# Embedding interaction tower: slots of the interaction placed by matmuls with slices of the identity

**Trace summary.** One profiled execution on the slowest core, in us unless ns is written; L12 is line 12 of the kernel. 1 busy time (PEld: TensorE's weight loads), 2 busy tenths in 40 slices (PEclk: granted clock), 3 DMA queues, 4 the chain that ended last, 5 costly groups with the idle time before them and its releaser, 6 DMA issues.

```text
span 123.0 us, 2219 instructions; the slowest of 8 cores (121.6 to 123.0 us)
## 1 busy us (share of the span) xinstructions
PE 96.2 (78%) x737; PEld 63.2 (51%) x737; DVE 75.3 (61%) x202; ACT 66.3 (54%) x198; POOL 81.5 (66%) x119
## 2 busy tenths in 40 slices
PE   0037167999649899769985679989999899879993
PEld 0026014452335577627553625654986775567791
DVE  0499794771764193995279934845787886795011
ACT  3100232115777778971773666199349877686312
POOL 4278888988888998888899888988870004130000
PEclk9999999999995899999999558999999999999999
DMA  2940491000950610001001000110110000000000
GB/s 75 179 159 21 117 334 34 21 21 12 262 216 13 196 25 21 21 21 27 18 14 21 21 21 15 23 21 21 21 24 5 0 3 0 5 0 0 5 0 0
DMA packets 2973, 6.21 MB, mean 50 GB/s; under 512 B 1233, under 2 KB 1490, under 8 KB 2706
## 3 DMA queue, kind: packets, MB, share of 16 engines
q1 hardware_dynamic: 866, 3.60, 8.8%
q0 software_dynamic: 1664, 1.71, 6.6%
q10 hardware_dynamic: 432, 0.76, 2.5%
HBM read 6.06 MB, written 0.00 MB: 49 GB/s over the span
## 4 chain that ended last, share of the span: by engine, by line
PE 47%; DVE 17%; issue 11%; ACT 10%; POOL 7%; DMA 6%; ACTq 0%; POOLq 0%
PE p_c L424 8%; PE p_z L436 8%; PE p_m L460 6%; POOL rows L350 6%; PE p_u L409 5%; DVE zs L1113 4%; PE p_q L393 4%; DMA rows<-table_in,idx 4%; DMA ids_sb<-ids_in 3%; DVE cvar L1079 3%; PE p_m L589 2%; ACT csq L774 2%; DVE rvar L1062 2%; DVE prod L1059 2%; ACT zs L803 2%
## 5 line engine op out<-in xcount | busy, mean ns | idle before, releaser
L350 POOL DMA_INDIRECT rows<-table_in,idx x52 | 51.1, 983 | 12.6 <-issue 9.0
L357 POOL MEMSET spacer<- 128x512 f32 x48 | 26.1, 544 | 0.1
L424 PE MATMUL p_c<-usb,wcg 128*128 128x512 f32 (+1 forms) x36 | 18.9, 622 | 1.8 <-DVE zs L1113 0.7
L1079 DVE TENSOR_REDUCE cvar<-csq 128x16 f32<-128x512 f32 (+1 forms) x18 | 11.2, 624 | 12.0 <-ACT csq L774 11.9
L1087 DVE TENSOR_TENSOR tx<-p_c,crstd 128x512 f32<-128x512 f32 (+1 forms) x18 | 11.3, 630 | 7.3 <-ACT crstd L782 5.8
L409 PE MATMUL p_u<-mix,rows_n 128*128 128x192 f32 (+4 forms) x66 | 12.3, 332 | 4.3 <-DVE rows_n L1070 4.3
L409 PEld LDWEIGHTS p_u<-mix,rows_n 128*128 128x128 f32 x66 | 10.8, 207 | 7.2 <-DVE rows_n L1070 6.1
L759 ACT ACTIVATE usb<-p_u 64x512 f32<-64x512 f32 (+1 forms) x18 | 9.8, 544 | 7.6 <-PE p_u L409 7.3
L436 PEld LDWEIGHTS p_z<-tx 128*64 128x64 f32 x256 | 10.2, 148 | 5.2 <-DVE tx L1087 2.8
L372 POOL COPY zs<-zst 32x40 f32<-32x40 f32 (+1 forms) x12 | 3.1, 256 | 14.8 <-DVE zst L1100 14.2
L436 PE MATMUL p_z<-tx 128*64 128x68 f32 x256 | 12.0, 240 | 0.6 <-DVE tx L1087 0.5
(11 more groups left out here) (139 smaller groups left out, 146.1 us busy)
## 6 DMA issues: line engine op xcount, KB each, us to landing
wl<-wl_in SPq DMA_DIRECT2D x1, 1280.0 KB
w<-w_in SPq DMA_DIRECT2D x1, 1280.0 KB
rows<-table_in,idx POOLq DMA_INDIRECT x52
w<-w_in SPq DMA_DIRECT2D x1, 512.0 KB
dense_pack<-dense_pack_in SPq DMA_DIRECT2D x1, 384.0 KB
rows_pack<-rows_pack_in ACTq DMA_DIRECT2D x1, 256.0 KB, 3.4
mix_pack<-mix_pack_in ACTq DMA_DIRECT2D x1, 247.0 KB
small_pack<-small_pack_in ACTq DMA_DIRECT2D x1, 238.5 KB
```

The costliest lines, as they stand in the source:

```text
L350: pool.indirect_dma_start(rows[:, t, h, :], None, A["table"], bass.IndirectOffsetOnAxis(ap=idx[:, n:n + 1], axis=0),).then_inc(s_landed[c] ...
L357: pool.memset(spacer[:], 0.0).then_inc(s_space, 1)
L424: pe.matmul(p_c[h][:, 0:w], wcg[:], usb[h][:, 0:w], start=True, stop=True).then_inc(s_c_in, 1)
L1079: dve.tensor_reduce(cvar[h][:, 0:size], csq[h][:, 0:size], AX.X, ALU.add).then_inc(s_cvar, 1)
```

**Timings so far.**

| what | value |
|---|---|
| time, median of 3 (lowest to highest) | 124.79 us (124.51 to 126.31) |
| profiled execution: its own time, span of its slowest core | 124.83 us, 123.0 us |
| spans of the 8 cores | 121.6 to 123.0 us |
| busy PE / PE weight load | 96.2 us (78%) / 63.2 us |
| busy DVE / ACT / POOL | 75.3 us (61%) / 66.3 us (54%) / 81.5 us (66%) |
| instructions PE / DVE / ACT / POOL | 737 / 202 / 198 / 119 |
| chain that ended last | PE 47%, DVE 17%, issue 11%, ACT 10%, POOL 7%, DMA 6% |

**Task.**

```python
e = jnp.stack([tbl_0[ids[:, 0]], ..., tbl_25[ids[:, 25]]], axis=1)   # 2048 x 26 x 64
x = layer_norm(dense_t @ Wd.T, gd, bd)                               # 2048 x 128
y = layer_norm(jnp.einsum('bnd,ed->bne', e, Ws), gs, bs)
y = jnp.einsum('bne,pn->bep', y, Wsi)                                # 32 projections
y = layer_norm(y, gsi, bsi)
T = jnp.concatenate([x[:, None, :], jnp.swapaxes(y, 1, 2)], axis=1)  # 33 x 128 a sample
Z = jnp.einsum('bnd,bmd->bnm', T, T)
out = layer_norm(Z[:, TRIL_I, TRIL_J] @ Wl.T, gl, bl)                # 528 -> 512, 384 live
h = jnp.concatenate([out_live, dense_t], axis=1)
h = jnp.maximum(h @ W_top1 + b_top1, 0.0)
h = jnp.maximum(h @ W_top2 + b_top2, 0.0)
return h @ W_top3
```

**Change tried.** The placing copies go. `place_slots` on TensorE multiplies the merged block with 32-column slices of the identity (16 matmuls a block) into the bank that `interaction_out` will use afterwards; VectorE copies partitions 0 to 95 of it to `zs`, ScalarE the last 32. Blocks 2 and 3 change their banks, and so do both halves of the last group's layer 1. All three orders are written anew: layer 2 and layer 3 of the first group move into the tail, and the placing and output of blocks 2 to 4 are interleaved differently. GpSimd ends with its gathers.

```diff
-        out_bank = [p_m, p_m, p_m, p_rt, p_u]
-        h1_bank, h2_bank = [(p_m, p_m), (p_q, p_c[0])], [(p_m, p_m), (p_z[1], p_c[1])]
+        out_bank = [p_m, p_m, p_rt, p_q, p_u]
+        h1_bank, h2_bank = [(p_m, p_m), (p_c[0], p_z[0])], [(p_m, p_m), (p_z[1], p_c[1])]
...
@@ TensorE
+            def place_slots(n):
+
+                first, size, _, _ = block_shape(n)
+                pe.wait_ge(s_mrg, n + 1)
+                if n == 0:
+                    pe.wait_ge(s_hp, 2)
+                if n == 1:
+                    pe.wait_ge(s_zT, 1)
+                if n == 2:
+                    pe.wait_ge(s_rt, len(CHUNKS))
+                if n == 3:
+                    pe.wait_ge(s_prod, len(CHUNKS))
+                if n == 4:
+                    pe.wait_ge(s_u, 2 * UNITS)
+                for b in range(GS):
+                    src = zst[:, first // GS:(first + size) // GS, b % 2, SLOTS:].rearrange("p g w -> p w g")
+                    dst = out_bank[n][:, 0:PLACE * size].rearrange("p (c g b) -> p c b g", b=GS, g=size // GS)
+                    for j in range(4):
+                        w = min(PLACE, USED - PLACE * j)
+                        last = pe.matmul(dst[PROJ * j:PROJ * j + PROJ, 0:w, b, :], ident[:, PROJ * b:PROJ * b + PROJ],
+                                         src[:, PLACE * j:PLACE * j + w, :], start=True, stop=True)
+                last.then_inc(s_pl_in, 1)
...
@@ ScalarE
-            def place_slots(n, b):
...
-                src = zst[PROJ * b:PROJ * b + PROJ, first // GS:(first + size) // GS, b % 2, SLOTS:].rearrange("p g w -> p w g")
-                dst = zs[:, :, first:first + size].rearrange("p c (g b) -> p c b g", b=GS)
-                for j in range(4):
-                    w = min(PLACE, USED - PLACE * j)
-                    last = act.activation(dst[PROJ * j:PROJ * j + PROJ, 0:w, b, :], src[:, PLACE * j:PLACE * j + w, :],
-                                          ACT.Copy)
...
+            def copy_last_slots(n):
+
+                q, w = 3 * PROJ, USED - 3 * PLACE
+                act.wait_ge(s_pl_in, n + 1)
+                act.activation(zs[q:, 0:w, first:first + size],
+                               out_bank[n][q:, 0:w * size].rearrange("p (c s) -> p c s", s=size),
+                               ACT.Copy).then_inc(s_zs, 1)
@@ VectorE
+            def copy_slots(n):
+
+                q = 3 * PROJ
+                dve.wait_ge(s_pl_in, n + 1)
+                dve.tensor_copy(zs[0:q, :, first:first + size],
+                                out_bank[n][0:q, 0:PLACE * size].rearrange("p (c s) -> p c s", s=size)).then_inc(s_zsv, 1)
...
@@ TensorE's order
             sum_features(7)
-            layer2_first(0)
             row_gram(10)
-            products(6, 0)
+            place_slots(2)
             project(7, 0)
-            layer2_first(1)
-            products(6, 1)
+            products(6, 0)
             project(7, 1)
-            layer3(0)
             sum_features(8)
-            products(7, 0)
+            layer1(0, 3)
             interaction_out(2, 0)
+            products(6, 1)
             project(8, 0)
+            products(7, 0)
             project(8, 1)
             interaction_out(2, 1)
             products(7, 1)
             interaction_out(2, 2)
+            place_slots(3)
             interaction_out(2, 3)
             products(8, 0)
             interaction_out(2, 4)
             products(8, 1)
+            interaction_out(3)
             join_var(2)
-            interaction_out(3)
+            place_slots(4)
+            seed_last(1)
+            join_var(3)
             interaction_out(4)
-            join_var(3)
             transpose_z(2)
+            seed_last(0)
             hold_clock(0)
             join_var(4)
             transpose_z(3)
-            seed_last(0)
-            seed_last(1)
+            layer2_first(0)
             transpose_z(4)
...
             layer2_last(1, 0)
+            layer2_first(1)
             layer2_last(0, 1)
             layer2_last(1, 1)
+            layer3(0)
             layer3(1)
```

More of the change, by code:

```diff
@@ L63 @@
 BLOCK_FROM = [STREAMS * FROM[lo] for lo, _ in BLOCK_UNITS]
-BY_DVE, BY_ACT, BY_POOL = [(0, 1), (0, 1), (0, 1), (0,), (0, 1)], [(2, 3), (2, 3), (2, 3), (1,), (2,)], [(), (), (), (2, 3), (3,)]
 GROUPS = [(0, 1), (2, 3, 4)]
@@ L273, in build @@
         s_mrg = sem("products_merged")
-        s_zs = sem("slots_placed_by_act")
-        s_zsv = sem("slots_placed_by_dve")
-        s_moved = sem("slots_moved_by_gpsimd")
+        s_pl_in = sem("slots_in_psum")
+        s_zs = sem("last_slots_ready")
+        s_zsv = sem("slots_ready")
         s_o_in = sem("interaction_out_in_psum")
@@ L444, in interaction_out @@
                     pe.wait_ge(s_zsv, n + 1)
-                    need(pe, s_moved, 4 * sum(len(by) for by in BY_POOL[:n + 1]))
                     if n == 0:
@@ L448, in interaction_out @@
                         pe.wait_ge(s_wlrow, 2)
[L449 to L457, removed]
                 for m in range(PLACE) if m is None else (m,):
@@ L507, in seed_last @@
                 first, size = group_samples(LAST)
+                pe.wait_ge(s_hp, 2)
                 if half == 0:
-                    pe.wait_ge(s_prod, len(CHUNKS))
-                    pe.wait_ge(s_hp, 2)
+                    pe.wait_ge(s_t, 2 * UNITS - 1)
                 else:
-                    pe.wait_ge(s_t, 2 * UNITS - 1)
+                    pe.wait_ge(s_zst, 2 * UNITS - 1)
                 pe.matmul(h1_bank[LAST][half][:, 0:2 * size].rearrange("p (m s) -> p m s", s=size), ident,
@@ L555, in hold_clock @@
                     pe.wait_ge(s_zst, 2 * UNITS)
-                pe.matmul(p_z[0][:, 0:256], ident, denseT[:, 0, :], start=True, stop=True)
+                pe.matmul(p_z[1][:, 0:256], ident, denseT[:, 0, :], start=True, stop=True)
             def layer3(g):
@@ L617, in _ @@
             project(0, 0)
+            transpose_rows(2)
+            project(0, 1)
+            row_gram(2)
             fold_bsi(4)
-            transpose_rows(2)
-            row_gram(2)
-            project(0, 1)
+            products(0, 0)
             sum_features(1)
             project(1, 0)
-            products(0, 0)
+            transpose_rows(3)
             products(0, 1)
-            transpose_rows(3)
+            row_gram(3)
             project(1, 1)
-            row_gram(3)
-            products(1, 0)
             dense_part(0)
             sum_features(2)
+            products(1, 0)
             products(1, 1)
@@ L636, in _ @@
             transpose_rows(4)
+            dense_part(1)
             row_gram(4)
-            dense_part(1)
+            place_slots(0)
             project(2, 1)
             interaction_out(0, 0)
+            sum_features(3)
             products(2, 0)
@@ L643, in _ @@
             interaction_out(0, 2)
-            sum_features(3)
+            project(3, 0)
             interaction_out(0, 3)
@@ L648, in _ @@
             interaction_out(0, 4)
-            project(3, 0)
+            project(3, 1)
             join_var(0)
-            project(3, 1)
             transpose_rows(5)
+            row_gram(5)
             products(3, 0)
-            row_gram(5)
             products(3, 1)
@@ L658, in _ @@
             sum_features(4)
+            place_slots(1)
             project(4, 0)
+            project(4, 1)
+            transpose_rows(6)
             interaction_out(1, 0)
-            transpose_rows(6)
+            row_gram(6)
             interaction_out(1, 1)
+            products(4, 0)
             interaction_out(1, 2)
-            row_gram(6)
             interaction_out(1, 3)
             interaction_out(1, 4)
-            products(4, 0)
-            project(4, 1)
+            sum_features(5)
             join_var(1)
-            sum_features(5)
-            transpose_z(1)
             project(5, 0)
             project(5, 1)
+            transpose_z(1)
+            transpose_rows(7)
             products(4, 1)
-            transpose_rows(7)
+            row_gram(7)
+            products(5, 0)
             seed_first()
-            row_gram(7)
+            transpose_rows(8)
+            products(5, 1)
             layer1(0, 0)
-            products(5, 0)
-            transpose_rows(8)
+            sum_features(6)
+            row_gram(8)
             layer1(0, 1)
-            row_gram(8)
-            products(5, 1)
-            sum_features(6)
             transpose_rows(9)
+            project(6, 0)
+            row_gram(9)
+            project(6, 1)
             layer1(0, 2)
[L689 to L692, removed]
             transpose_rows(10)
             sum_features(7)
-            layer2_first(0)
             row_gram(10)
+            place_slots(2)
+            project(7, 0)
             products(6, 0)
-            project(7, 0)
-            layer2_first(1)
+            project(7, 1)
+            sum_features(8)
+            layer1(0, 3)
+            interaction_out(2, 0)
             products(6, 1)
```

(180 more changed lines are left out.)

**Estimate beforehand.** Bounds: gathers at GpSimd's pace to about 91 us, then TensorE's backlog. TensorE's sum, earlier norm and copy, less the tail, give about -2 us, earlier row work and units another 2 us: 120.6 us, between 116.8 and 124.2.

**After the run.** Run time went down by 0.65%.

The kernel after takes 123.95 us (median of 25 runs; 124.81 us before, also 25): ratio 0.9935, 95% interval 0.9921 to 0.9949, so 0.8 us faster. Times of experiments are medians of the runs in which no die's clock was lower than the other's, except where it says otherwise. The copies are gone as meant, but behind 88 us TensorE had waited only 0.4 us for them.

The account below looks back on a forecast made before the run.

Parts of the forecast that it names:

- Copies of 10.5 and 10.1 us go, 2 and 1.5 us come, placing costs 5 us of TensorE: All five blocks: small copies leave VectorE and ScalarE, two wide ones a block come; 16 matmuls cost about 1.0 us a block.
- Before 80 us TensorE waits and its granted clock falls; shorter chains should shorten both: Before 80 us: TensorE waits for VectorE's and ScalarE's chains, so it has room for placing; no size given.
- The sum on TensorE behind 90 us is 2.8 us in, 3.3 us out: Behind 90 us: placing blocks 2 to 4 enters; the first group's layers 2 and 3 and a 0.46 us wait leave.
- Norm and transposed copy of block 2 run ahead of block 4, 1.5 to 2 us: Near the end: block 3's norm and block 2's transposed copy precede block 4, not the last layer 1; saves 1.5 to 2 us.
- Another 2 us from the earlier row work and units: Last chunk's row work and units come earlier, saving another 2 us beside the about 2 us of the other terms.
- The tail gives back about 1 us: Tail: about 1 us is lost again, since half of the moved layer 2 stands in front of the last one.
- placing in TensorE's order puts five waits on merges into an engine with a backlog: Rival, on TensorE: with strided matmuls at twice the estimate too, the kernel ends at 127 us; chance of slower 0.07.

**Why the prediction was wrong.**

120.6 us was forecast, 123.95 us came: faster, but by 0.8 us instead of 4.2. The main cause of the small gain: the change frees 16 us on VectorE and ScalarE, and the end of this kernel is set by two other things, the arrival of gathered rows up to about 88 us and then TensorE's own throughput, where the change puts back nearly all that it takes away, about 4.4 us each way. Shown by leaving placing matmuls out: with all but one of the sixteen gone in each of the last three blocks, 1.8 us of TensorE, the time fell by 1.8 to 2.2 us; with the same done in the first two blocks, as much work over 20 us earlier, by 0.4 to 0.6 us, which can't be told from nothing (the span of a run's median core fell by 1.9 us and by 0.1 us).

- "Copies of 10.5 and 10.1 us go, 2 and 1.5 us come, placing costs 5 us of TensorE": right. Measured 2.1 us, 1.45 us and 5.2 us (1.27 to 1.28 us a block of 64, 0.7 us a block of 32).
- "Before 80 us TensorE waits and its granted clock falls; shorter chains should shorten both": right between 60 and 80 us. The clock from 70 to 80 us was 0.69 to 0.88 of full speed on the eight cores and is 1.00 on all of them. It is lower from 40 to 50 us instead (0.80 to 0.95, where it was 0.96 to 1.00), and what is won ends at the waits for rows.
- "The sum on TensorE behind 90 us is 2.8 us in, 3.3 us out": the sizes were nearly right (2.69 us in; 3.0 us out, counted from start to start), and the last unit's row work did move up: its `sum_features` starts at 98.21 us instead of 101.83, the last chunk's Gram matmuls at 94.77 us instead of 97.48, though not at the 92 us forecast. But the order had put more in: a quarter of the first group's layer 1 (0.67 us), a seed of the last group's (0.63 us, which before ran in a wait of the tail), and block 3's variance join and one chunk's Gram matmuls (about 0.2 us each). Three waits of 1.4 us that went out were not in the sum either. That makes about 4.4 us in and 4.4 us out, and from unit 6's first matmul to block 4's output the train is 0.30 us shorter. An earlier start of one unit inside a train without gaps gives nothing back.
- "Norm and transposed copy of block 2 run ahead of block 4, 1.5 to 2 us": this step failed. From block 4's output to the last transposed copy it was 5.07 us and is 5.04 us. The copy needs block 2's transposition on TensorE, and that one stands behind block 4's output in the order (copy from 110.41 us, output from 108.61 us). Block 4's own norm was held the same way: its variance join ran at 111.27 us, behind that transposition and other work, though VectorE had its input ready at 110.75. The order of the engine that feeds the copy was not read.
- "Another 2 us from the earlier row work and units": this step failed most. What comes of it is the 1.2 us by which unit 6 begins earlier, and that is where the rows cap it: in the kernel after every core waits for gathered rows between 81 and 88 us, 0.6 to 1.3 us at its longest wait, and GpSimd issues its last gather near 91 us in both kernels. On the cores that ran undisturbed with the memset between gathers halved, the time fell by 2.4 us more. The prediction named the gathers as a bound and then let units start earlier than their rows. On the slowest core part of the cap is the order: it waits 0.65 us for rows that only unit 7 needs, since their transposition stands ahead of unit 6's `sum_features`; moving it behind was not tried. The forecast also added up high: its terms without this one make 1.0 to 1.5 us, not 2.
- "The tail gives back about 1 us": 0.67 us.
- The rival, "placing in TensorE's order puts five waits on merges into an engine with a backlog": no wait on a merge is to be seen (block 0's placing waits 0.6 us for ScalarE to free its bank), and the matmuls took what was estimated.

The reorder was no dressing: with placing by TensorE in the old order the kernel took 127 us, with the new order and the old copies 134 us (block 0's output then waited 3.88 us for ScalarE), with both 123.95 us. The 0.8 us comes of the two together; each, as it was tried, loses alone.

Two places of the Trainium skill bear on this. "Perfetto Trace Analysis", section "Optimization Strategy", says that a kernel can have regimes between which the most contended engine changes; the trace agrees, with GpSimd's gathers (GpSimd has 57% of the chain that ended last) up to 88 us and TensorE (10.00 of 10 us busy from 100 to 110 us) behind it. "TensorE: Matmul & The Clock Gate", section "Why this matters for your kernels", says that matmuls whose output has few rows (few PSUM partitions) run side by side when each output lies in another group of 32 partitions; the trace agrees: the 20 matmuls of block 4's output, 32 partitions by 128 columns in turn to the four groups, start 62 ns apart (1.23 us from 108.61 us), where matmuls of 128 partitions by 128 columns start 0.22 us apart (three of layer 1 from 92.92 us take 0.66 us). The placing matmuls, to the same groups, start 80 ns (80 and 48 columns) and 44 ns (40 and 24 columns) apart.

**What to carry to other kernels.**

Before pricing work that leaves an engine, cut the span into stretches by what the slowest resource waits for, and ask of each stretch whether the saving can get past its cap: here 16 us saved on two engines had to pass an arrival time and a saturated engine. In a stretch where an engine shows no wait, only the sum of its own work counts, so list all that an order moves into the stretch, and not just what the change is named after. To move a chain ahead, every engine in it must have it ahead, the one that transposes too.

**What the runs showed of the hardware.**

The memset between gathers does something: with 256 instead of 512 columns ScalarE and VectorE of one die stood still for up to 22.8 and 27.5 us at a time on a core, the last of these standstills ending at the latest 2.2 us after the last memset, while the other die's cores ran 2.4 us faster; with 448 columns the median core gained about 1 us, and core 1 or core 3 lost it again in each of ten runs. The cause was not found.

A wait of TensorE can cost more than its length: with the old copies in the new order it waited 3.88 us at 54 to 58 us, its granted clock was 0.86 and 0.80 on average from 50 to 60 and from 60 to 70 us (1.00 in both stretches in the kernel after), that is partly at the lower of the two levels, 1.2 instead of 2.4 GHz, and eight instructions of `sum_features` behind the wait took 2.61 us instead of 1.41 us. The kernel before shows the same behind a wait of 2.43 us that ended at 68.64 us (2.50 us for eight instructions that take 1.36 us in the kernel after); the kernel after, which waits 1.16 us at that place, kept a granted clock of 1.00 there.
